# High and low parts of the row maxima by reductions of one column buffer, and new orders of the mixer's steps

**Profile.** How to read it: one execution, slowest core, us unless ns; L and a number is a source line. 1 busy time by engine, 2 the same in 40 slices (tenths; PEclk the granted TensorE clock), 3 DMA queues, 4 the chain that set the end, 5 groups by cost and what they waited for, 6 DMA issues and landing times.

```text
span 397.4 us, 5580 instructions; the slowest of 8 cores (394.3 to 397.4 us)
## 1 busy us (share of the span) xinstructions
PE 383.5 (96%) x2208; PEld 291.7 (73%) x2208; DVE 223.8 (56%) x331; ACT 168.1 (42%) x227; POOL 180.2 (45%) x142
## 2 busy tenths in 40 slices
PE   7899999999999999998999899999999999999996
PEld 5788778888888878775445334788878888888884
DVE  4711864944732997698646703531393673743493
ACT  1744183164065135228475665435436228124121
POOL 3559059176047353664241822226709737303033
PEclk9999999999999999999999989999999999999999
DMA  7847108237034000000110401001703605100002
GB/s 214 258 169 202 64 23 204 93 106 202 11 102 158 6 0 2 0 2 2 54 54 2 139 25 53 2 0 63 238 19 103 200 14 166 45 3 0 0 2 106
DMA packets 9386, 30.84 MB, mean 78 GB/s; under 512 B 1040, under 2 KB 1424, under 8 KB 9360
## 3 DMA queue, kind: packets, MB, share of 16 engines
q1 hardware_dynamic: 9360, 30.48, 24.6%
HBM read 29.43 MB, written 1.05 MB: 77 GB/s over the span
## 4 chain that ended last, share of the span: by engine, by line
PE 76%; DVE 14%; ACT 5%; DMA 2%; issue 1%; POOL 1%; SPq 1%; DVEq 0%; POOLq 0%
PE banks L908 38%; PE banks L916 14%; PE banks L976 8%; PE banks L1056 8%; PE banks L1026 4%; DMA stage<-weights 2%; PE banks L983 2%; DVE first L726 2%; PE banks L1009 1%; DVE top L727 1%; DVE mag L729 1%; DVE keep L748 1%; DVE h L755 1%; ACT probs L677 1%; DVE h L768 1%; PE banks L884 1%
## 5 line engine op out<-in xcount | busy, mean ns | idle before, releaser
L516 POOL TENSOR_TENSOR w<-stage,w 128x1024 fp32r<-128x1024 f32 x26 | 64.8, 2512 | 69.1 <-ACT w L584 69.0
L908 PE MATMUL banks<-xt_hi,w 128*128 128x512 f32 (+1 forms) x304 | 83.5, 358 | 2.0 <-DVE xt_lo L710 0.9
L908 PE MATMUL banks<-xt_hi,wb 128*128 128x512 f32 x256 | 80.0, 390 | 0.9 <-DVE h L768 0.9
L768 DVE TENSOR_TENSOR h<-h,banks 128x512 f32<-128x512 f32 x32 | 22.0, 686 | 97.6 <-ACT h L617 97.6
L617 ACT ACTIVATE h<-banks 128x512 f32<-128x512 f32 x32 | 19.1, 598 | 118.7 <-PE banks L908 118.7
L908 PEld LDWEIGHTS banks<-xt_hi,w 128*128 128x128 f32 x304 | 54.3, 189 | 11.6 <-DVE xt_lo L710 2.9
L908 PEld LDWEIGHTS banks<-xt_hi,wb 128*128 128x128 f32 x256 | 48.0, 188 | 11.8 <-DVE h L768 1.7
L908 PE MATMUL banks<-xt_lo,w 128*128 128x512 f32 (+1 forms) x152 | 54.0, 355 | 0.0
L908 PE MATMUL banks<-xt_lo,wb 128*128 128x512 f32 x128 | 49.9, 390 | 0.0
L516 POOL TENSOR_TENSOR odd<-stage,odd 128x1024 fp32r<-128x1024 f32 x8 | 21.4, 2696 | 58.9 <-ACT odd L584 58.9
L916 PE MATMUL banks<-odd 128*128 128x512 f32 x192 | 45.3, 393 | 1.2 <-POOL odd L543 1.2
(11 more groups left out here) (110 smaller groups left out, 497.6 us busy)
## 6 DMA issues: line engine op xcount, KB each, us to landing
stage<-weights SPq DMA_DIRECT2D x53, 512.0 KB, 3.8
residual<-tokens SPq DMA_DIRECT2D x4, 256.0 KB, 3.7
out<-residual SPq DMA_DIRECT2D x3, 256.0 KB, 2.1
cos<-cosines SPq DMA_DIRECT2D x1, 256.0 KB, 10.3
sin<-sines SPq DMA_DIRECT2D x1, 256.0 KB, 10.5
out<-residual SPq DMA_DIRECT2D x2, 128.0 KB, 1.8
ident<-identity SPq DMA_DIRECT2D x1, 64.0 KB, 5.6
```

The costliest lines, as they stand in the source:

```text
L516: pool.tensor_tensor(piece_home(n, 1), stage[:, n % SLOTS, :], piece_home(n, 0).bitcast(FP32), ALU.subtract).then_inc(w_lo_by_pool, 1)
L768: dve.tensor_tensor(h[u % 2][:, r, :], h[u % 2][:, r, :], gu[:, r % 2, 1, :], ALU.mult).then_inc(h_done, 1)
L908: last = nc.tensor.matmul(gu[:, r % 2, kind, at], w[a][:, k, r, :], xt[b][:, k, at], start=k == 0 and n == 0, stop=k == KC - 1 and n == 2)
```

**Timings so far.**

| what | value |
|---|---|
| time, median of 2 | 398.22 us (398.20 to 398.24) |
| the profiled execution | 399.19 us, span 397.4 us on its slowest core |
| spans of the 8 cores | 394.3 to 397.4 us |
| TensorE busy | 383.5 us (96%) |
| VectorE, ScalarE, GpSimd busy | 223.8, 168.1, 180.2 us |
| chain that ended last | TensorE 76%, VectorE 14%, ScalarE 5% of the span |
| maxima (L827) | 32 reductions, mean 1218 ns |

**Task.**

```python
x = x + 0.5 * ffn(layernorm(x))          # silu(gate) * up, 2 of 4 kept by size, then down
x = x + attention(layernorm(x))          # x: 8 x 512 x 512
x = x + 0.5 * ffn(layernorm(x))

def attention(x):                        # 16 query heads, 4 key and value heads of 32
    Q, K, V = heads(x @ W_q), heads(x @ W_k), heads(x @ W_v)
    scores = einsum('bhqd,bhkd->bhqk', rope(Q), rope(tile(K))) / 32 ** 0.5
    return merge(softmax(scores) @ tile(V)) @ W_o
```

**Modification.** The negated maxima no longer go to a small buffer of their own: the reduction writes them into the third of every 32 columns of the column buffer. The high part is a reduction (maximum, negated) along an axis of length one, rounded to fp32r, and the low part is the sum of high part and negated maximum along an axis of length two. The column buffer is doubled, the second one being cleared in a new step. The factor of the fourth pass is no longer all ones but -1 in the first row of each head, 1 in the second and 0 elsewhere; VectorE makes it from the identity in four small instructions before the first feed-forward part. The lists of steps of all engines, the jobs' order and the PSUM banks of some of them are new. `ADDED_TO` is empty, so that nothing comes of the code for added exponentials.

```diff
-        ones_r = sb("ones_r", [P, P], FP32R)
+        chosen = sb("chosen", [P, P], FP32R)
+        chosen_rows = sb("chosen_rows", [P, 2])
...
-        neg_max = sb("neg_max", [P, 2, TILES, KVH])
...
-        max_columns = mag[:, 2, :].rearrange("p (t n) -> p t n", t=TILES)
+        max_columns = [half.rearrange("p (t n) -> p t n", t=TILES) for half in (mag[:, 2, :], h[0][:, 0, :])]
...
-                       ("turn", 2), ("v", 0), ("norm", 3), ("turn", 3))
+                       ("turn", 2), ("v", 0), ("norm", 3), ("clear", 1), ("turn", 3))
...
         PE_STEPS = steps("""
-            project.0 project.1 project.2 project.3 project.4 project.5 rows.xxx v.1 rows.aaxbb v.2 rows.yyy v.3
-            rows.yyy project.6 max_turn.0 rows.xxx max_turn.1 rows.aaaabyyyaxxxbbyyaaaxxbaxxxbaxxb sum.00 sum.01
-            rows.xxxyaa sum.02 rows.xxx sum.03 max_turn.2 value.00 rows.yyyy value.01 value.02 rows.xxxx sum.10 value.03
-            rows.xxxxb value.10 rows.yxxxb sum.11 rows.aaxyxx value.11 rows.byyabbb value.12 max_turn.3 value.13
-            rows.yyyybbb sum.12 rows.bbyxyy value.20 rows.yxxbb sum.13 rows.axxx value.21 rows.axx value.22 rows.yxaa
-            max_turn.4 sum.20 rows.yyyy value.23 sum.21 sum.22 rows.xxxx value.30 sum.23 rows.yyyy value.31 sum.30
-            rows.yyyy value.32 sum.31 sum.32 sum.33 value.33
+            project.0 project.1 project.4 project.2 project.3 project.5 rows.xxx v.3 rows.bbyaa v.1 rows.yyy v.2
+            rows.yyy project.6 max_turn.0 rows.xxx max_turn.1 rows.aaaaxxxbbyyyaxxxaaxxbaxxxbbyya value.00 sum.00
+            rows.yyyyaa sum.01 rows.yyy value.01 max_turn.2 sum.02 rows.xxxx sum.03 rows.axxx value.02 rows.byyy sum.10
+            rows.byyxbbb value.03 rows.byyyxbb sum.11 rows.bbyxxx value.10 max_turn.3 value.11 sum.12 rows.xxxx sum.13
+            rows.byxxxb value.12 sum.20 rows.xxxyaa value.13 rows.a sum.21 rows.xxyxaa value.20 max_turn.4 rows.axxxyaaa
+            value.21 value.22 rows.yyyy sum.22 sum.23 rows.yyyybbbb sum.30 sum.31 value.23 rows.yyyy value.30 value.31
+            sum.32 value.32 sum.33 value.33
             """)
...
         DVE_STEPS = steps("""
-            rotate.0 rotate.1 rotate.2 split.1 rotate.3 split.2 rotate.4 rotate.5 max.001 max.010 max.011 max.000
-            max.020 max.031 max.030 max_split.0 max.021 max_split.1 rotate.6 max.100 max.101 max.110 max.111 max.120
-            max.131 max.200 max.121 max.130 max_split.2 max.220 max.221 normalise.0 max.210 max.211 max.231 max.310
-            max.230 max.201 max_split.3 max.300 max.311 max.301 max.321 max.320 normalise.1 max.331 max.330 max_split.4
+            rotate.0 rotate.1 split.1 rotate.4 rotate.2 rotate.3 split.2 rotate.5 max.011 max.000 max.001 max.010
+            max.020 max.031 max.030 max_split.0 max.021 max_split.1 rotate.6 max.130 max.101 max.110 max.100 max.111
+            max.131 max.121 max.210 max.120 max.200 max_split.2 max.230 max.211 normalise.0 max.231 max.310 max.221
+            max.220 max.201 max_split.3 max.301 max.331 max.311 normalise.1 max.321 max.320 max.330 max.300 max_split.4
             normalise.2 normalise.3 scale_o.3 split_o.3
             """)
...
-        PAIRS = {("max_turn", 0): 2, ("max_turn", 1): 3, ("max_turn", 2): 1, ("max_turn", 3): 0, ("max_turn", 4): 2, ("project", 4): 0, ("project", 5): 1, ("project", 6): 3}
+        PAIRS = {("max_turn", 0): 0, ("max_turn", 1): 3, ("max_turn", 2): 0, ("max_turn", 3): 0, ("max_turn", 4): 0, ("project", 4): 0, ("project", 5): 1, ("project", 6): 3}
+        ADDED_TO = {}
...
-                    pool.wait_ge(mask_step, MASK_STEPS * (BLOCKS + 1))
-                    pool.memset(max_columns, 0.0).then_inc(columns_cleared, 1)
+                    pool.wait_ge(*((mask_step, MASK_STEPS * (BLOCKS + 1)) if index == 0 else (xt_turned, TILES + 1)))
+                    pool.memset(max_columns[index], 0.0).then_inc(columns_cleared, 1)
...
-                    wait(act, value_done, unit - RING + 1)
-                    wait(act, sum_done, unit - RING + 1)
+                    if g > 0:
+                        act.wait_ge(value_done, unit - RING + 1)
+                        if (g - 1, kt) in ADDED_TO:
+                            act.wait_ge(*ADDED_BY[g - 1, kt, pair])
+                        else:
+                            act.wait_ge(sum_done, SUM_AT[g - 1, kt] + 1)
...
+            dve.wait_ge(ident_loaded, 16)
+            dve.tensor_reduce(chosen_rows[:, 0:1], ident[:, 0:P:HEAD], AX.X, ALU.add, negate=True).then_inc(chosen_step, 1)
+            dve.tensor_reduce(chosen_rows[:, 1:2], ident[:, 1:P:HEAD], AX.X, ALU.add).then_inc(chosen_step, 1)
+            dve.wait_ge(chosen_step, 2)
+            dve.tensor_reduce(chosen_rows[:, 0:1], chosen_rows[:], AX.X, ALU.add).then_inc(chosen_step, 1)
+            dve.wait_ge(chosen_step, 3)
+            dve.tensor_copy(chosen[:], chosen_rows[:, 0:1].broadcast_to((P, P))).then_inc(chosen_step, 1)
...
                     dve.wait_ge(max_done, MAX_AT[index] + 1)
-                    dve.tensor_reduce(neg_max[:, g % 2, t, 2 * pair:2 * pair + 2], pair_of(step, index),
+                    dve.wait_ge(columns_cleared, g % 2 + 1)
+                    if g > 1:
+                        dve.wait_ge(max_turned, len([turned for turned in MAX_SPLITS if turned[0] <= g - 2]))
+                    dve.tensor_reduce(max_columns[g % 2][:, t, 2 * pair * HEAD + 2:2 * (pair + 1) * HEAD:HEAD], pair_of(step, index),
                                       AX.X, ALU.max, negate=True).then_inc(maxima_done, 1)
                 if step == "max_split":
+
                     g, a, b = MAX_SPLITS[index]
-                    high, low = (max_columns[:, :, a * HEAD + at:b * HEAD:HEAD] for at in range(2))
+                    parts_of = max_columns[g % 2][:, :, a * HEAD:b * HEAD].rearrange("p t (h n) -> p t h n", n=HEAD)
                     dve.wait_ge(maxima_done, max(REDUCED_AT[g, t, pair] for t in range(TILES) for pair in range(a // 2, b // 2)) + 1)
-                    dve.wait_ge(columns_cleared, 1)
-                    if index > 1:
-
-                        dve.wait_ge(max_turned, index)
-                    dve.tensor_copy(high.bitcast(FP32R), neg_max[:, g % 2, :, a:b]).then_inc(max_hi_done, 1)
-                    dve.wait_ge(max_hi_done, index + 1)
-                    dve.tensor_tensor(low, neg_max[:, g % 2, :, a:b], high, ALU.subtract).then_inc(max_split_done, 1)
+                    dve.tensor_reduce(parts_of[:, :, :, 0].bitcast(FP32R), parts_of[:, :, :, 2:3], AX.X, ALU.max,
+                                      negate=True).then_inc(max_high_done, 1)
+                    dve.wait_ge(max_high_done, index + 1)
+                    dve.tensor_reduce(parts_of[:, :, :, 1], parts_of[:, :, :, 0:4:2], AX.X, ALU.add).then_inc(max_split_done, 1)
...
-                        left, right = ones_r[rows, :], max_rows[rows, g % 2, :]
+                        left, right = chosen[rows, :], max_rows[rows, g % 2, :]
```

More of the change, by code:

```diff
@@ L192, in macaron_layer @@
         columns_cleared = sem("columns_cleared")
+        chosen_step = sem("chosen_step")
         max_done = sem("max_done")
         maxima_done = sem("maxima_done")
-        max_hi_done = sem("max_hi_done")
+        max_high_done = sem("max_high_done")
         max_split_done = sem("max_split_done")
@@ L204, in macaron_layer @@
         o_taken = sem("o_taken")
+        added_by_dve = sem("added_by_dve")
+        added_by_pool = sem("added_by_pool")
         columns_done = sem("columns_done")
@@ L250, in wait_home_free @@
                 wait(eng, *((scores_done, SCORE_STEPS) if q < 4 else (value_done, UNITS)))
+                if q >= 4:
+                    eng.wait_ge(sum_done, len(SUM_AT))
             else:
@@ L302, in scale_outputs, with added_into, add_exponentials @@
             eng.tensor_tensor(o, o, inverse_rows, ALU.mult).then_inc(o_done, 1)
+        def added_into(g, unit):
+            return [kt for kt in range(TILES) if ADDED_TO.get((g, kt)) == unit]
+        def add_exponentials(eng, index, done):
+            g, kt, pair = index
+            to = ADDED_TO[g, kt]
+            other, into = (probs[:, (g * TILES + unit) % RING, 2 * pair:2 * pair + 2, :] for unit in (kt, to))
+            eng.wait_ge(exp_done, max(EXP_AT[g, unit, pair] for unit in (kt, to)) + 1)
+            eng.wait_ge(value_done, g * TILES + to + 1)
+            for earlier in added_into(g, kt) + [unit for unit in added_into(g, to) if unit < kt]:
+                eng.wait_ge(*ADDED_BY[g, earlier, pair])
+            eng.tensor_tensor(into, into, other, ALU.add).then_inc(done, 1)
         def split_outputs(eng, g):
@@ L313, in reads_until @@
         def reads_until(p):
-            return 2 * (p + 1) if p < EARLY else EARLY + p + 1
+            order = [q for step, q in DVE_STEPS if step == "rotate"]
+            return sum(2 if q < EARLY else 1 for q in order[:order.index(p) + 1])
         def rotate_rest(eng, p, step_done, before, done):
@@ L382, in macaron_layer @@
```

(73 more changed lines are left out.)

**Estimate beforehand.** TensorE was taken to bound the kernel from 160 to 260 us. The sum was 398.2 - 1.7 (split) + 0.6 (slots) - 0.3 (exponentials) = 396.8, with part of the clock's dip 396.3 us, between 394.0 and 398.7.

**Outcome.** Run time went up by 1.0%.

| kernel | time, median | ratio to the kernel before, 95% interval |
|---|---|---|
| before | 398.22 us | |
| after | 402.3 us (lowest 401.68) | 1.0103 (1.009 to 1.0116) |

The change makes the kernel 1% slower, where 396.3 us were forecast. Executions in which a whole die ran at a lower clock are left out of the ratios, and of the first runs of the four experiments, which met die 0 at a clock of 0.90, only the spans of die 1 are used (the kernel before took 393.9 to 399.7 us there, median 397.3).

A forecast was written before the change was run, and what follows sets the result against it.

The forecast's parts named there:

- The split by reductions: Last split of the maxima, from 225.12 us: two VectorE instructions fall to 0.18 us each, TensorE's 1.71 us wait goes.
- The half microsecond allowed for the clock: From 220 to 230 us: part of the clock's dip (0.89 on the slowest core) may go, taking 396.8 to 396.3 us.
- More slots and the exponentials: Mixer: 135 row slots for 133 cost up to 0.6 us; TensorE's 0.9 us wait for exponentials shrinks by 0.3 us.
- The orders judged by slots and the wait for exponentials: Mixer, 160 to 260 us: a new order gains only part of TensorE's 3.94 idle us; +0.6 for slots, -0.3 for exponentials.
- The clock counted only as a gain: The sum's only clock term: part of the dip at 220 to 230 us may go, 396.8 to 396.3 us.
- The worst case named: New order makes exponentials or maxima late for TensorE two or three times, by a microsecond each: 399.5 us.

**Why the prediction was wrong.**

The forecast was 396.3 us (394.0 to 398.7) and a gain; measured were 402.3 us and a loss of 1.03% (0.9 to 1.16%). The main cause is the new order in which the projections are made, rotated and rounded at the opening of the mixer. It makes TensorE stand 1.3 us, and on part of the cores 1.0 us more, before early score products, and after that the granted clock falls on most cores to 0.50, the lower level of 1.2 GHz, for 3 to 14 us. With that opening alone put back the changed kernel took 396.77 us (0.9941 of the kernel before); with that opening alone put into the kernel before it took 405.93 us (1.0179).

- **The split by reductions: right, and underrated.** Forecast: the last split's 1.33 and 1.19 us fall to about 0.18 each and a wait of 1.71 us at the turn goes. With the new split and all old orders the two instructions took 0.18 and 0.19 us inside a GpSimd subtraction of 2.37 us, and the wait was gone. On cores at full clock the median span fell from 394.8 to 393.2 us, the 1.6 us that the wait promised. The time fell by more, by 0.72% (2.9 us), as the old wait had also gone with the lower clock: 74 of 160 core executions (one core in one execution) had a mean clock below 0.999 with the kernel before, 2 of 32 with the split alone. In the one profiled execution of the kernel before all eight cores stood the 1.7 us and two fell behind it. The half microsecond allowed for the clock was too little.
- **Why it works.** The cast and the subtraction were stretched while GpSimd subtracted two SBUF tiles, and each ended 0.03 to 0.05 us after a GpSimd instruction did (226.45 after 226.42, 227.68 after 227.63); reductions with an output of the same size at the same moment were not stretched. The Trainium skill (SBUF — State Buffer, "SBUF: two separate sides") has VectorE and GpSimd share one pair of ports under an exclusive lock, which VectorE takes in a two-port mode, or for an instruction with two SBUF inputs against a GpSimd instruction that reads SBUF. By that rule the old subtraction waits, the old cast too if it ran in a two-port mode, which no run here shows, and the new reductions, with one SBUF input each and outside such a mode, don't. The trace agrees: 1.33 and 1.19 us against 0.18 and 0.19.
- **More slots and the exponentials: small, and near the forecast.** Up to 0.6 us were charged for 135 slots in place of 133, and 0.3 us taken off for shorter waits, 0.3 us net. On cores at full clock the changed kernel with the old opening has the same median span, 393.2 us, as the split with all old orders. The waits for exponentials and maxima did shrink, from 1.1 us to 0.7 on most cores, and TensorE was busy 0.3 us longer from 153 to 262 us (106.95 against 106.62 us on core 0), so the two terms cancel. The times, 396.77 and 395.94 us, have ratios whose intervals overlap.
- **The orders judged by slots and the wait for exponentials: the step that failed.** The forecast said that a new order could gain only part of the 3.94 us in which TensorE stood, took 0.3 us off for the exponentials, and put nothing on the opening. The lists in the diff showed the danger: VectorE's `rotate.4`, which waits for a copy by ScalarE, moved ahead of `rotate.2` and `rotate.3`, on which the early score products hang. And that copy waits until `index + 1` = 5 projections have ended, a count that fits the old order only: its own projection now ended third, at 159.20 us, and the copy began behind the fifth, at 162.11. The low part of the second half of the keys was ready at 161.74 us before, 3.5 us ahead of TensorE's need at 165.20; after, TensorE had ended its projections at about 164.83 and waited until 166.14.
- **The clock counted only as a gain.** The worst case named was waits of a microsecond, two or three times, and 399.5 us. Two such waits came, but the clock that falls behind them was not in it: this term, put at nothing, measured more than the waits. With the two waits filled by ten idle products, whose results nobody reads, the clock stayed at 1.00 from 160 to 250 us on all eight profiled cores and the kernel took 398.56 us (0.9996, 0.9967 to 1.0025). So in the sum, in hundredths of the kernel before: split -0.72, other orders +0.13 (not told from zero), the waits with the idle products in them 0.9996 - 0.9941 = +0.55 (0.2 to 0.9 by the two intervals), the clock behind them 1.0103 - 0.9996 = +1.07 (0.7 to 1.4). In microseconds of 398.2: -2.9, +0.5, +2.2, +4.3, together the +4.1 measured, as they must be, each term being the step from one kernel to the next. The idle products held the real work up by 0.47 us, so the waits alone are nearer 1.7 us and the clock nearer 4.8, estimates from these rows; the trace has 1.31 + 1.00 us of waiting, and the four cores that kept the full clock in the changed kernel had a median span of 395.0 us, 1.8 above 393.2.

Beside the falling clock stands the Trainium skill (TensorE: Matmul & The Clock Gate, "What's actually happening"): the gate passes 2.4 GHz to a busy engine and 1.2 GHz otherwise. These are the two levels seen here, and filling the waits removes the lower one.

Three points are open. The waits are not enough by themselves to bring the lower clock: 4 of the 56 core executions of the changed kernel kept it at 0.999 or more, and with the opening alone in the kernel before one profiled core of eight stood 1.3 and 1.0 us and ran at 1.00 from 160 us to the end; what decides it isn't shown. Whether the first wait alone would bring it on all cores was not tried; on three of the eight profiled cores it had come before the second wait could arise, on the other five it came only behind the second. And the new order was never run with ScalarE's wait counted in the new order; from the rows the low part of the keys would then be ready near 163.3 us, an estimate, before TensorE needs it at 164.83, so that the same order might lose nothing with the count put right. The opening costs 1.8% in the kernel before and 1.6% (1.0103 against 0.9941) in the changed one, which these intervals do not tell apart.

**What to carry to other kernels.**

When a diff redraws the order of several engines, follow the first consumer on the bounding engine back through each list, and ask whether something that waits for another engine has moved ahead of its inputs; counts of steps don't show it. Check too that every wait on a counter still means what it meant: a count by index goes wrong without an error when the order changes. Two waits of 1.3 and 1.0 us on TensorE cost 6.5 us here with the granted clock (2.2 + 4.3), so price such a wait with and without it, and when the order can't be mended, idle products in the wait are a cheap test and a part of the cure. When a small VectorE instruction is stretched behind GpSimd, a form with one SBUF input is worth trying.

**What the hardware showed that was not expected.**

- Waits of only 1.3 and 1.0 us on an engine busy for 97% of the span went with a mean clock below 0.999 in 52 of 56 core executions, and the loss differs by core: 1.7 to about 7 us of full clock in the same execution of the same program.
- A core that falls early loses more clock but skips the second wait, since its slower products use up the delay: in the changed kernel's profiled execution the three cores that lost about 7 us have no second wait, the other five have.
- With the old opening the eight cores of the changed kernel's program took 393.0 to 394.3 us in the profiled execution, against 396.6 to 400.9 us with the new one: waits in one place spread the cores apart, and the time is that of the unluckiest.
